# Dense expert products between the quarters of the second routing, with silu computed by ScalarE

## The diff under test

Between the quarters PE now multiplies dense pairs 0, 1, 2 and 3, one after each quarter's logits, pair 4 ahead of the ranks and pair 5 behind them; the dummies there are gone. The down product of an expert stands two experts behind its pairs instead of one. Four experts' activations are kept instead of two, in tiles that held intermediate results. ACT computes silu in one instruction in place of a tanh, so the product that DVE formed from the tanh is gone, for the dense pairs and for the tiles, and so is the factor 0.5 in the weights. ACT takes the silu of pairs 0 to 2 behind the copies of quarters 1 to 3, and DVE takes the hidden values of pairs 0 to 2 ahead of the routing and of pair 3 ahead of its wait for the ranks. The transposes of the second layer take banks 0 and 3 in place of 5 and 6.

```diff
 
 K, CELL_QK = 7, 5
 R2I, R2G, R2H, R2Y = 12, 2, 3, 4
+HD = 4
 HOT, HOTG = 24, 4
 SPREAD = 8
 WARM = 6
@@ -214,10 +215,10 @@
 
             return t.rearrange("p b c t -> p (b c t)").rearrange("p (b t) -> p b t", t=n)
 
-        th2, gg2, hh2 = (rows(t, I) for t in (thz, prod, hs))
+        th2, hh2 = (rows(t, I) for t in (thz, hs))
         hT2 = xg[:].rearrange("p b h d -> p (b h d)").rearrange("p (b t) -> p b t", t=I)
-        thd, ggd = (rows(t, 2 * I) for t in (thc, ca))
-        hhd = [rows(t, 2 * I) for t in (zz, cask)]
+        thd = rows(thc, 2 * I)
+        hhd = [rows(t, 2 * I) for t in (zz, cask, ca, prod)]
         rows2 = rhs32[:, 0:(TT - DN) * (D + 1)].rearrange("p (i d) -> p i d", d=D + 1)
         wtmp = sb("wtmp", [P, DN, TOPK, E])
         wden = sb("wden", [P, DN, E])
@@ -290,12 +291,12 @@
             "nig0_ready", "nig_ready", "cell_step", "squares_ready", "var_ready", "c2ve_ready", "rstd_h", "scale_ready"))
         s_ca, s_prod, s_zz, s_vs, s_h1, s_hs = (sem(n) for n in (
             "ca_ready", "prod_ready", "zz_ready", "vs_ready", "h1_ready", "hs_ready"))
-        s_g, s_thg, s_gg, s_hh, s_htp, s_hts = (sem(n) for n in (
-            "gate_up_psum", "tanh_gate", "gated", "ffn_h", "hT_psum", "hT_copied"))
+        s_g, s_thg, s_hh, s_htp, s_hts = (sem(n) for n in (
+            "gate_up_psum", "silu_gate", "ffn_h", "hT_psum", "hT_copied"))
         s_fid, s_fill, s_slot, s_id1 = (sem(n) for n in ("fill_ids_ready", "slots_filled", "slots_ready", "pair_ids_ready"))
         s_disp, s_rows2 = sem("rows_dispatched"), sem("second_rows_copied")
-        s_dg, s_dth, s_dgg, s_dhh, s_dy, s_dacc = (sem(n) for n in (
-            "dense_gate_up", "dense_tanh", "dense_gated", "dense_h", "dense_y", "dense_added"))
+        s_dg, s_dth, s_dhh, s_dy, s_dacc = (sem(n) for n in (
+            "dense_gate_up", "dense_silu", "dense_h", "dense_y", "dense_added"))
         s_in2 = [sem(f"slot_rows_in{b}") for b in range(R2I)]
         s_scat2 = [sem(f"y2_scattered{b}") for b in range(R2Y)]
         s_yin = [sem(f"ypair_loaded{c}") for c in range(4)]
@@ -335,6 +336,10 @@
                     step(u, b)
             for j in range(full * w, n + lag):
                 step(j // w, j % w)
+
+        def turned(l, q):
+
+            return bank[3 * (q % 2)] if l else bank[5 + q % 2]
 
         def dense_set(n):
 
@@ -682,7 +687,7 @@
 
             def transposed(l, q):
                 act.wait_ge(s_x1T[l], q + 1)
-                a.activation(x1T[:, quarter(q), :].rearrange("p i t -> p (i t)"), bank[5 + q % 2][:, :],
+                a.activation(x1T[:, quarter(q), :].rearrange("p i t -> p (i t)"), turned(l, q)[:, :],
                              ACT.Copy).then_inc(s_x1Tc[l], 1)
 
             normed(0, x, 0)
@@ -809,21 +814,24 @@
             act.wait_ge(s_perm[0], 1)
             for k, ids in enumerate((x1[:, DN:, D:D + 1], rows2[:, :, D:D + 1])):
                 a.activation(ids.bitcast(I32), pid[:, k, DN:].unsqueeze(2), ACT.Copy).then_inc(s_id1, 1)
+
+            def dense_silu(n):
+
+                p = dense_set(n)
+                act.wait_ge(s_dg, n + 1)
+                at_least(act, s_dhh, n - 1)
+                a.activation(thd[:, n % 2], GUd[p][0], ACT.Silu).then_inc(s_dth, 1)
+
             for c in range(4):
                 normed(1, xres, c)
                 transposed(1, c)
+                if c:
+                    dense_silu(c - 1)
+            dense_silu(3)
             act.wait_ge(s_top[1], 1)
             a.activation(ex[:], den[:], ACT.Exp, scale=-1.0).then_inc(s_ex[1], 1)
-
-            def dense_tanh(n):
-
-                p = dense_set(n)
-                act.wait_ge(s_dg, n + 1)
-                at_least(act, s_dgg, n - 1)
-                a.activation(thd[:, n % 2], GUd[p][0], ACT.Tanh, scale=0.5).then_inc(s_dth, 1)
-
-            for n in range(CH * (E - 1)):
-                dense_tanh(n)
+            for n in range(4, CH * (E - 1)):
+                dense_silu(n)
 
             def loop2(s):
 
@@ -839,8 +847,8 @@
                     a.activation(hT2[:, j % R2H, :], HT2, ACT.Copy).then_inc(s_hts, 1)
                 if 0 <= s < N2:
                     act.wait_ge(s_g, s + 1)
-                    at_least(act, s_gg, s - R2G + 1)
-                    a.activation(th2[:, s % R2G, :], GU2[s % R2G][:, 0:I], ACT.Tanh, scale=0.5).then_inc(s_thg, 1)
+                    at_least(act, s_hh, s - R2G + 1)
+                    a.activation(th2[:, s % R2G, :], GU2[s % R2G][:, 0:I], ACT.Silu).then_inc(s_thg, 1)
                 if 0 <= s - 3 < N2:
                     j = s - 3
                     act.wait_ge(s_y[1], j + 1)
@@ -851,7 +859,7 @@
             for s in range(-2, N2 + 3):
                 loop2(s)
                 if s in (-2, 0):
-                    dense_tanh(CH * E - 2 if s < 0 else CH * E - 1)
+                    dense_silu(CH * E - 2 if s < 0 else CH * E - 1)
 
 
         @block.tensor
@@ -869,7 +877,7 @@
                 if q >= 2:
                     pe.wait_ge(s_x1Tc[l], q - 1)
                 for i in range(4):
-                    ins = t.transpose(bank[5 + q % 2][:, i * P:(i + 1) * P], x1[:, 4 * q + i, 0:D], ident[:])
+                    ins = t.transpose(turned(l, q)[:, i * P:(i + 1) * P], x1[:, 4 * q + i, 0:D], ident[:])
                 ins.then_inc(s_x1T[l], 1)
 
             def route_logits(l, q, w):
@@ -1101,28 +1109,30 @@
 
                 pe.wait_ge(s_dhh, CH * (e + 1))
                 at_least(pe, s_dacc, e - 1)
+                if e == 1:
+                    pe.wait_ge(s_slot, 1)
                 for i in range(DN):
                     for c in range(CH):
-                        ins = t.matmul(Yd[e % 2][:, i, :], hhd[e % 2][:, c, i * P:(i + 1) * P],
+                        ins = t.matmul(Yd[e % 2][:, i, :], hhd[e % HD][:, c, i * P:(i + 1) * P],
                                        rec2[:, e, DOWN + c * D:DOWN + (c + 1) * D], start=(c == 0), stop=(c == CH - 1))
                 ins.then_inc(s_dy, 1)
 
             pe.wait_ge(s_late, 64)
-            idle = (bank[3], x1T[:, DN:2 * DN, :].rearrange("p i t -> p (i t)"))
+            idle = (bank[4], x1T[:, DN:2 * DN, :].rearrange("p i t -> p (i t)"))
             keep_clock(12, *idle)
             for q in range(4):
                 route_transposes(1, q)
                 route_logits(1, q, router)
-                if q in (0, 3):
-                    dense_in(min(q, 1))
-                else:
-                    keep_clock(2, *idle)
+                dense_in(q)
+            dense_in(4)
             route_rank(1)
-            keep_clock(3, *idle)
-            for e in range(1, E - 1):
+            dense_in(5)
+            dense_down(0)
+            for e in range(3, E - 1):
                 for c in range(CH):
                     dense_in(CH * e + c)
-                dense_down(e - 1)
+                dense_down(e - 2)
+            dense_down(E - 3)
             pe.wait_ge(s_exp[1], 1)
             expert_of = {0: pe.value_load(expert[1][0:1, 0:1], min_val=0, max_val=E - 1)}
 
@@ -1221,7 +1231,7 @@
                     done(v.tensor_tensor(wsum[:], wt[:, :, 0], wt[:, :, 1], ALU.add))
                     done(v.tensor_scalar(wsum[:], wsum[:], 1e-10, None, ALU.add))
                     done(v.reciprocal(kmax[:], wsum[:]))
-                    done(v.scalar_tensor_tensor(wh[1][:], wt[:], 0.5, wide(kmax[:].unsqueeze(2), [P, TT, TOPK]), ALU.mult, ALU.mult))
+                    done(v.tensor_tensor(wh[1][:], wt[:], wide(kmax[:].unsqueeze(2), [P, TT, TOPK]), ALU.mult))
 
             def route(l):
 
@@ -1245,6 +1255,8 @@
                 if l == 0:
                     for e in range(E // 2, E):
                         fold_z(e)
+                else:
+                    dense_hidden(3)
                 dve.wait_ge(s_rank[l], 1)
 
                 f, n = FROM[l], TT - FROM[l]
@@ -1435,16 +1447,12 @@
             for c in range(4):
                 done(combine(0, c)[0])
                 moments(1, xres, c)
-            route(1)
-
             def dense_hidden(n):
 
                 e, c, p = n // CH, n % CH, dense_set(n)
                 dve.wait_ge(s_dth, n + 1)
-                v.scalar_tensor_tensor(ggd[:, n % 2], thd[:, n % 2], 1.0, GUd[p][0], ALU.add, ALU.mult).then_inc(s_dgg, 1)
-                dve.wait_ge(s_dgg, n + 1)
-                at_least(dve, s_dy, e - 1)
-                v.tensor_tensor(hhd[e % 2][:, c], GUd[p][1], ggd[:, n % 2], ALU.mult).then_inc(s_dhh, 1)
+                at_least(dve, s_dy, e - HD + 1)
+                v.tensor_tensor(hhd[e % HD][:, c], GUd[p][1], thd[:, n % 2], ALU.mult).then_inc(s_dhh, 1)
 
             def dense_add(e):
 
@@ -1458,23 +1466,26 @@
 
                 b = j % R2G
                 dve.wait_ge(s_thg, j + 1)
-                v.scalar_tensor_tensor(gg2[:, b], th2[:, b], 1.0, GU2[b][:, 0:I], ALU.add, ALU.mult).then_inc(s_gg, 1)
-                dve.wait_ge(s_gg, j + 1)
                 at_least(dve, s_htp, j - R2H + 1)
```

(27 more changed lines are left out.)

## The computation

```python
x = x + attn(layernorm(x))      # 8 experts, top 2: a gated cell with convolution, q, k, v
x = x + ffn(layernorm(x))       # 8 experts, top 2: below
...
logits = xt @ router_w.T
topk_vals, topk_idx = jax.lax.top_k(logits, TOP_K)
g = jax.nn.sigmoid(topk_vals)
g = g / (g.sum(axis=-1, keepdims=True) + 1e-10)
for e in range(E):
    ge = jnp.sum(jnp.where(topk_idx == e, g, jnp.zeros_like(g)), axis=-1)
    h = jax.nn.silu(xt @ w_gate[e]) * (xt @ w_up[e])
    out = out + ge[:, None] * (h @ w_down[e])
```

## Where the time went without the edit

| | before |
|---|---|
| median of 3 runs | 388.89 us |
| the three runs | 428.15, 388.89, 376.01 us |
| profiled execution, its own time | 381.96 us |
| its span | 380.1 us |
| PE busy | 318.9 us (84%) |
| DVE busy | 254.3 us (67%) |
| ACT busy | 171.7 us (45%) |
| POOL busy | 212.7 us (56%) |
| mean granted clock of PE | 0.941 |
| POOL idle between two scatters of the dispatch, where nothing is waited for | 0.30 us |

### Profiler output for the unedited kernel

One profiled execution on the slowest core, in us unless ns is written; L12 is line 12 of the kernel. 1 busy time (PEld: TensorE's weight loads), 2 busy tenths in 40 slices (PEclk: granted clock), 3 DMA queues, 4 the chain that ended last, 5 costly groups with the idle time before them and its releaser, 6 DMA issues.

```text
span 380.1 us, 6697 instructions
## 1 busy us (share of the span) xinstructions
PE 318.9 (84%) x1827; PEld 242.0 (64%) x1827; DVE 254.3 (67%) x880; ACT 171.7 (45%) x491; POOL 212.7 (56%) x250
## 2 busy tenths in 40 slices
PE   7999978997888888889797869776998799999910
PEld 3899947786677777777676754352655466666610
DVE  4979716877777776778788853928963875545506
ACT  3837766655554455455356610451111135566510
POOL 7999772555676666656676440420765305556630
PEclk9758999999999999999999959899999999999975
DMA  7999844232222332322345206000111211222134
GB/s 227 342 168 155 242 176 149 82 110 105 100 98 109 138 125 108 109 94 94 134 142 177 99 22 228 2 0 0 49 51 42 69 44 49 85 74 75 43 115 189
DMA packets 32037, 41.99 MB, mean 110 GB/s; under 512 B 8193, under 2 KB 23233, under 8 KB 31873
## 3 DMA queue, kind: packets, MB, share of 16 engines
q1 hardware_dynamic: 27408, 31.55, 27.4%
q0 software_dynamic: 4256, 8.74, 7.3%
q10 hardware_dynamic: 336, 1.28, 0.9%
HBM read 15.90 MB, written 10.32 MB: 69 GB/s over the span
## 4 chain that ended last, share of the span: by engine, by line
PE 49%; issue 14%; DVE 14%; POOL 10%; DMA 6%; ACT 4%; another core or an unknown queue 2%; ACTq 0%; SPq 0%; POOLq 0%; DVEq 0%
PE psum L1013 10%; PE psum L1060 8%; POOL yrows L660 7%; PE psum L1033 5%; PE psum L1096 4%; PE psum L1038 3%; PE psum L1054 3%; DVE x L1430 2%; DMA blocks<-yrows 2%; PE psum L878 2%; POOL xslots L654 2%; PE psum L936 2%; DVE wraw L1419 2%; PE psum L1070 2%
## 5 line engine op out<-in xcount | busy, mean ns | idle before, releaser
L626 POOL TENSOR_TENSOR rh<-c2ve,neghalf 128x8 f32<-128x8 f32 (+1 forms) x23 | 34.1, 1482 | 45.6 <-DVE c2ve L1406 44.9
L660 POOL DMA_INDIRECT yrows<-yx,blocks x31 | 29.6, 955 | 36.3 <-ACT yx L849 32.6
L601 POOL DMA_INDIRECT xg<-xrows,gidx x39 | 38.3, 983 | 14.0 <-issue 11.3
L612 POOL DMA_INDIRECT yrows<-yx,sidx x39 | 39.3, 1009 | 12.1 <-issue 8.4
L1013 PE MATMUL psum<-yx,blocks 128*128 128x256 f32 (+1 forms) x184 | 43.3, 358 | 1.1 <-DMA blocks<-rec 1.1
L1013 PE MATMUL psum<-wraw,blocks 128*128 128x256 f32 (+1 forms) x92 | 22.4, 366 | 17.2 <-DVE wraw L1419 15.4
L1096 PE MATMUL psum<-x1T,rec 128*128 128x512 f32 x64 | 31.3, 626 | 5.3 <-DVE wraw L1447 5.3
L1141 PE MATMUL psum<-rec,yx 128*128 x62 | 32.0, 598 | 0.0
L1013 PEld LDWEIGHTS psum<-yx,blocks 128*128 128x128 f32 x184 | 29.2, 191 | 3.0 <-ACT yx L798 1.3
L1013 PEld LDWEIGHTS psum<-wraw,blocks 128*128 128x128 f32 x92 | 14.4, 188 | 25.0 <-issue 23.9
L1430 DVE SCALAR_TENSOR_TENSOR x<-blocks,wh,x 128x128 f32<-128x128 f32 x56 | 16.1, 353 | 18.4 <-DMA blocks<-yrows 18.1
(11 more groups left out here) (229 smaller groups left out, 817.3 us busy)
## 6 DMA issues: line engine op xcount, KB each, us to landing
blocks<-rec SPq DMA_DIRECT2D x23, 523.0 KB
blocks<-yrows SPq DMA_DIRECT2D x7, 512.0 KB, 4.8
blocks<-wd SPq DMA_DIRECT2D x23, 128.0 KB
wraw<-in_L_attn_w_up SPq DMA_DIRECT2D x4, 512.0 KB, 6.0
blocks<-xslots SPq DMA_DIRECT2D x31, 64.5 KB
xslots<-zrow SPq DMA_DIRECT2D x1, 1984.0 KB, 24.0
x<-in_L_attn_hidden_states SPq DMA_DIRECT2D x4, 256.0 KB, 4.5
rec<-in_L_ffn_w_gate SPq DMA_DIRECT2D x1, 1024.0 KB, 11.8
```

What stands on the lines that cost most here:

```text
L601: g.indirect_dma_start(xg[:, b, h, :], None, xrows, bass.IndirectOffsetOnAxis(ap=gidx[0][:, unit(j) + h:unit(j) + h + 1], axis=0)).then_in ...
L612: g.indirect_dma_start(yrows[0], bass.IndirectOffsetOnAxis(ap=sidx[0][:, unit(j) + h:unit(j) + h + 1], axis=0), yx[:, (j + 2) % RY, 0, h * ...
L626: g.tensor_tensor(rh[:, 0:n], c2ve[:, 0:n], neghalf[:, 0:n * NH].rearrange("p (h k) -> p h k", h=n), ALU.pow).then_inc(s_rh, 1)
L660: g.indirect_dma_start(yrows[1], bass.IndirectOffsetOnAxis(ap=xin2[:, j % R2I, D:D + 1].bitcast(U32), axis=0), yb2[:, j % R2Y, :], None).t ...
```

## A guess before measuring

The prediction took TensorE to bound the last stage, with GpSimd's 24-scatter dispatch setting the sparse tiles' start. Routing +1.4, waits -3.5 and clock +1 gave -1.1 us from the profiled 381.96: 381 us, range 373 to 393.

## Measured

Run time went up by 0.89%.

| | before | changed |
|---|---|---|
| median of 26 runs each | 384.5 us | 387.03 us |
| ratio to before, 95% interval | | 1.0089 (1.0048 to 1.0129) |
| profiled execution, its own time | 381.96 us | 381.92 us |
| its span | 380.1 us | 379.8 us |
| first combine of the layers' outputs, start | 233.66 us | 231.78 us |

The ratio leaves disturbed executions out, of each kernel those over 1.5% above its own fastest; the medians hold all of them.

A forecast was written before the change was run, and what follows sets the result against it.

The forecast's parts named there:

- with three more products done ahead they should not bind: In GpSimd's dispatch: two binding waits for dense products, 1.63 and 2.51 us, would vanish, giving back 3.5 us.
- The routing chain, +1.4 us: Between quarters and slots: ScalarE's silu and table load +0.8, activations on VectorE ahead of routing and ranks +0.6.
- table loads on the path again: Rival: table loads fall on the critical path, 8 us lost, 390 us; slower by over 2% had chance 0.18.
- The clock, +1 us for an idle TensorE ahead of the tiles: Before the sparse tiles: TensorE, done early, idles some microseconds, so first tiles may run at low clock, +1 us.
- the forecast case: Before the sparse tiles: TensorE finishes the dense experts early, idles, and may start the first tiles at low clock, +1 us.
- the rival that the forecast named: Clock stays low over much of the sparse stage: 8 us lost, 390 us; slower by over 2% had chance 0.18.
- The sparse tiles: In the last stage: TensorE sets the pace, 19.00 of 19.00 us busy, so VectorE's shorter chains bring nothing.

## Looking back

### Why the prediction was wrong

The forecast was 381 us and -1.1 us on the span, "within 2%" as the likeliest case. The kernel became 0.9% slower by the ratio (1.0048 to 1.0129) and 0.7% by the medians: within 2%, inside the range of 373 to 393 us, but it moved the other way. Of the 6 us between 381 and the median of 387.03, 2.5 are the change, 1.0 is the gain that did not come, and 2.5 are the level, since I went from one profiled execution (381.96) and the median of 26 runs of the kernel before is 384.5. That the time fell inside the range is no merit of the mechanism, whose largest term failed.

**The main cause.** While GpSimd issues one scatter after another, 1.26 us apart, TensorE's semaphore updates come late. In the traces they are up to 3.1 us late from the fifth or sixth scatter on and stop after eight to ten; nearly all that are held longer come back 2 to 5 us behind the start of the last scatter before a pause. The kernel before paused the dispatch in time, because each group of four scatters waited for a count of dense products that TensorE had not reached. The change has six pairs done when the slots are ready instead of two (four more; the forecast counted three), so four of the five waits pass and 20 scatters run without a pause. The updates then came 13 to 16 us late, TensorE was idle for 10.85 us (3.50 us before), its clock fell to the low level and two dense pairs took 5.32 us instead of 3.70. Its dense work ended at 302.1 us, 2 us after the rows of the first tile had landed; the first tile began 5.90 us behind the last scatter instead of 4.11. These 1.79 us are the largest term of the 1.6 us that the changed profile is longer by.

With the counts raised by four the same kernel started its tiles 4.11 us behind the last scatter again, so the lateness is gone. The ratio went from 1.0089 (1.0048 to 1.0129) to 1.0008 (0.9951 to 1.0065), intervals that overlap, so the times do not show by themselves that this repaired the loss. With the waits taken out of the kernel before, it became 4.3% slower (1.0338 to 1.0529). With two waits for landed scatters in their place, which do not ask about TensorE at all, it was back at 1.0027 (0.9931 to 1.0122; 1.010 by the medians). So the holding of updates is shown, and that the pauses matter. How much of the timed loss of the changed kernel it makes is read from one pair of profiles.

**The step that failed: "with three more products done ahead they should not bind", -3.5 us.** I read the waits of 1.63 and 2.51 us as a price of the dispatch, to be had back. They were the pauses in which TensorE's word got through. The waits that come early did pass, as forecast; the last one bound for 3.53 us in place of two that summed to 3.5 beyond their spacing. The dispatch, with all its waits, was shortened by 0.47 us, not by 3.5. The trace of the kernel before had the sign in it: both scatters were released by "remote" and not by TensorE's products, ScalarE took in one go, at 293.93, two pairs whose products stood in the trace from 287.40 on. An update that comes long after its instruction, for two engines at once, is not slow work, and I passed over it.

**The routing chain, +1.4 us.** The forecast was that ScalarE's silu and its table load would delay the slots. Right in mechanism, roughly right in size. From the first combine to the slots the two profiles have 30.52 and 30.97 us, +0.45. But the first dense pair ran at the low clock for longer in one than in the other (3.43 and 2.89 us). Taking off what each had above the 1.96 us of full clock leaves 29.05 and 30.04 us, +1.0. The kernel before with silu alone, whose pair ran at full clock, had 28.82 us. In all four traces with the change the stretch was longer (30.97, 31.24, 32.98 and 33.00 us) than in the four without it (28.82, 28.83, 30.51 and 30.52 us). No run has the new order of the routing without the rest, so this chain stays a rival for a part of the timed loss. The first table load lies on this path: the next normalisation starts behind it and TensorE waited 0.56 us for it.

**The table loads.** There are three more, at 1.28 us each; only the first is on the path, so "table loads on the path again" did not come true. The Trainium skill (ScalarE: Activation LUTs, What ACT_TABLE_LOAD costs) puts a change of set at about 2.66 us with a drain. This case disagrees: ScalarE's copy ends at 245.56, the load starts at 245.57 and the silu at 246.87, so the switch took 1.30 us in all. Silu by ScalarE alone, in the old order, gave 0.9969 (0.9908 to 1.0030).

**The clock, +1 us for an idle TensorE ahead of the tiles.** The clock did fall for idle time, but earlier than I had it: TensorE was idle while it waited for its own updates, 282.6 to 293.4 us, and paid 1.6 us on the two dense pairs. It was not idle ahead of the tiles, since it was late; first tile to end was 77.79 us against 77.98, so the +1 did not come there. Where the raised waits made it early, the forecast case came about: 11.79 us idle, a first dense pair of 3.62 us, and 81.23 us from first tile to end, 2.4 us of the difference between the first and the third tile. This was the rival that the forecast named, and the raised waits gained nothing over the kernel before.

**The sparse tiles.** Right: TensorE sets the pace, 19.00 of 19.00 us busy before and after, and halving VectorE's work there changed nothing.

Sum: forecast +1.4 - 3.5 + 1 = -1.1 us. Measured in the profiles from the first combine on: +0.45 (routing) - 0.47 (dispatch) + 1.79 (TensorE late) - 0.19 (first tile to the end) = +1.6 us; the timed ratio says +3.4 us (+1.8 to +5.0), that is 0.0089 of 384.5, and the medians +2.5. The rest, and why the clock fell twice in the routing of two changed kernels (slots 33.0 us behind the combine), stays open. So does the mechanism by which a stream of scatters holds TensorE's updates: the runs show when they stop and that pauses bring them back, not where they wait, nor why two long-held ones came back while the stream ran on (5.4 and 7.9 us late).

### What to carry to other kernels

A wait that looks like a cost may be what lets another engine's signals through: before counting its time as a gain, take it out alone and look at who depends on it. When work moves ahead of a wait that counts it, ask whether the wait's number has to move too (here it took away the lateness, but no gain over the kernel before is shown). In a trace, compare the time of an instruction with the time of the engine that waits for it; two instructions of one engine that are answered late and in one go point to a held signal, not to slow work.

### What the runs showed of the hardware

- A stream of indirect scatters from GpSimd, one each 1.26 us, holds back TensorE's semaphore updates: they stand 0.02 us behind the product outside the stream, up to 3.1 us from the fifth or sixth scatter on, and stop after eight to ten. The release came 2.0 (two waits for landings), 3.1 (before), 3.5 (changed), 4.1 and 4.9 us (no waits) behind the start of the last scatter of a run. Without a pause VectorE waited 19.76 us for one. Two updates held for over 5 us came back in the middle of a stream, 5.4 us (counts raised by four) and 7.9 us (two waits for landings) behind the end of their products.
- In the three kernels with the longest holds (the changed one and the two without waits) TensorE's last products are issued singly, with 0.4 to 1.7 us between them, before it stops.
- A scatter's row of 0.96 us is not its transfer: the last one of the changed kernel starts at 296.11 and is in the chain of waits for 2.28 us until it has landed. The Trainium skill (Perfetto Trace Analysis, DMA Instruction — SWDGE (GPSIMD)) says that the row ends when the descriptors have been written; the trace agrees.
- Silu and the exponential are not in one table set here: the changed kernel loads a table ahead of the first silu, ahead of the exponential and behind it. A load costs 1.28 us, and the next activation starts 0.02 us behind its end.
- TensorE's dense pair behind 2.21 us of idle time ran at the low clock (3.42 us against 1.96), although 10 us of dummies stood ahead of that gap.
